# Attention probabilities reach the value products by block transposes and SBUF transfers alone, and keys are read in contiguous blocks

**Profile.** The page is one execution under the profiler, slowest core; times in us unless marked ns, Lnnn a source line. Parts: engine busy times, 40 slices in busy tenths (PEclk is TensorE's granted clock), DMA queues, the critical chain, the costliest instruction groups (busy, mean ns, idle before and its releaser), DMA issues.

```text
span 347.4 us, 5505 instructions; the slowest of 8 cores (342.4 to 347.4 us)
## 1 busy us (share of the span) xinstructions
PE 312.1 (90%) x1742; PEld 246.3 (71%) x1742; DVE 252.3 (73%) x570; ACT 252.0 (73%) x556; POOL 225.4 (65%) x268
## 2 busy tenths in 40 slices
PE   5096899999899989998999999999999999898974
PEld 2065769765866779687967896788677878697953
DVE  3814798796949477787867896688668966977655
ACT  1179973749967678699749975998779776977732
POOL 2469867948783769558845996498829990793400
PEclk9679999999999989999999999999999999999999
DMA  7957650346715703562425542563255223343101
GB/s 198 267 175 149 165 113 2 87 107 149 164 46 115 182 2 112 153 161 62 122 63 151 151 123 68 146 153 108 67 144 167 87 77 93 74 122 98 32 0 62
DMA packets 47342, 39.23 MB, mean 113 GB/s; under 512 B 4560, under 2 KB 36944, under 8 KB 47312
## 3 DMA queue, kind: packets, MB, share of 16 engines
q1 hardware_dynamic: 47168, 38.70, 42.6%
q10 hardware_dynamic: 144, 0.17, 0.4%
HBM read 26.79 MB, written 0.52 MB: 79 GB/s over the span
## 4 chain that ended last, share of the span: by engine, by line
PE 53%; ACT 14%; DVE 9%; SPq 8%; DMA 6%; POOL 4%; issue 4%; ACTq 0%; DVEq 0%; POOLq 0%
PE ring L1378 20%; PE O_ps L1378 10%; PE ring L1383 10%; PE ring L1384 8%; SPq L763 4%; ACT ring L1050 4%; ACT ring L1055 4%; DMA rope_b<-in_mask 3%; PE ring L1535 3%; ACT probs L1010 3%; DMA moved<-probs 2%; SPq L739 2%; ACT PT_high L950 2%; PE ring L1505 1%; DVE Y L1320 1%
## 5 line engine op out<-in xcount | busy, mean ns | idle before, releaser
L1383 PE MATMUL ring<-xnT_high,W 128*128 128x256 f32 (+1 forms) x256 | 89.5, 366 | 10.2 <-ACT ring L1050 3.3
L849 POOL TENSOR_SCALAR W<-landed 128x512 fp32r<-128x512 int32 x80 | 49.5, 618 | 51.4 <-PE ring L1384 43.7
L1384 PE MATMUL ring<-xnT_low,W 128*128 128x256 f32 (+1 forms) x256 | 82.8, 338 | 0.0
L1055 ACT ACTIVATE ring<-ring,ratios 128x256 f32<-128x256 f32 x160 | 63.6, 457 | 6.7 <-PE ring L1384 6.5
L1050 ACT ACTIVATE ring<-ring,ratios 128x512 f32<-128x512 f32 x96 | 60.7, 708 | 10.4 <-PE ring L1384 9.6
L1383 PEld LDWEIGHTS ring<-xnT_high,W 128*128 128x128 f32 x256 | 48.1, 188 | 26.2 <-ACT ring L1050 11.7
L1261 DVE CUSTOM_DVE_ANT_0 probs<-ring,mask_row 128x128 f32<-128x128 f32 (+5 forms) x64 | 48.0, 754 | 23.7 <-PE ring L1378 23.3
L1010 ACT ACTIVATE probs<-probs,negmax 128x128 f32<-128x128 f32 (+5 forms) x64 | 49.8, 779 | 15.9 <-DVE negmax L1261 15.1
L867 POOL TENSOR_TENSOR rope_a<-rope_a,rope_b 128x512 f32<-128x512 f32 x32 | 41.1, 1285 | 21.8 <-DVE rope_b L1247 14.8
L1384 PEld LDWEIGHTS ring<-xnT_low,W 128*128 128x128 f32 x256 | 48.3, 189 | 2.9
L950 ACT ACTIVATE PT_high<-ring 128x512 fp32r<-128x512 f32 (+1 forms) x68 | 29.7, 481 | 22.7 <-PE ring L1535 22.7
(11 more groups left out here) (137 smaller groups left out, 653.4 us busy)
## 6 DMA issues: line engine op xcount, KB each, us to landing
landed<-in_qw_q SPq DMA_DIRECT2D x32, 256.0 KB, 3.8
landed<-in_qw_o SPq DMA_DIRECT2D x32, 256.0 KB, 3.4
moved<-probs SPq DMA_DIRECT2D x112, 64.0 KB, 2.3
R_sb<-rinv_rows SPq DMA_DIRECT2D x64, 64.0 KB, 2.1
probs<-in_x SPq DMA_DIRECT2D x4, 512.0 KB, 7.4
landed<-in_qw_k SPq DMA_DIRECT2D x8, 256.0 KB, 3.5
landed<-in_qw_v SPq DMA_DIRECT2D x8, 256.0 KB, 4.0
landed<-in_w_base_t SPq DMA_DIRECT2D x4, 256.0 KB, 3.5
```

Of the source, the lines that this page charges most:

```text
L849: nc.gpsimd.tensor_scalar(W[:, weight_slot(w), :], landed[:, m % LANDING, 0:HID], -ZERO, 1.0, ALU.add, ALU.mult).then_inc(weight_done, 1)
L1055: done = nc.scalar.activation(bank[:, two(n)], bank[:, two(n)], ACT.Copy, scale=by)
L1383: nc.tensor.matmul(dst, weights, high, start=first, stop=True, skip_group_check=True)
L1384: return nc.tensor.matmul(dst, weights, low, start=False, stop=True, skip_group_check=True)
```

**Starting point.**

| what | value |
|---|---|
| time, median of 3 | 349.1 us (347.11 to 358.7) |
| profiled execution's own time | 349.16 us |
| its span, slowest core | 347.4 us (cores 342.4 to 347.4) |
| PE busy | 312.1 us, 90% |
| DVE busy | 252.3 us, 73% |
| ACT busy | 252.0 us, 73% |
| POOL busy | 225.4 us, 65% |
| DMA | 39.23 MB; first queue 42.6% of 16 engines' span |
| chain that ended last | PE 53%, ACT 14%, DVE 9%, DMA 6%, POOL 4% |

**Computes.**

```python
xn = _layernorm(x)                                   # x: (2, 1024, 512)
q, k, v = (_dequant_matmul(xn, qw, scales) ...)      # 32 query heads, 8 key/value heads, 128 wide
q, k = _apply_rope(q, cos, sin), _apply_rope(k, cos, sin)
scores = jnp.einsum('bhqd,bhkd->bhqk', q, jnp.repeat(k, 4, 1)) / math.sqrt(128)
scores = jnp.where(causal, scores, jnp.finfo(scores.dtype).min)
attn = jax.nn.softmax(scores, axis=-1)
ctx = jnp.einsum('bhqk,bhkd->bhqd', attn, jnp.repeat(v, 4, 1))
...
x = x + _dequant_matmul(ctx, qw_o, scales_o) + ffn(xn)   # ffn: base matrix and two of eight LoRA experts
```

**Patch.** PE turns no probabilities. Every row of every head goes through the squares on DVE (in place in `probs`, now kept with one block for each of the 4 groups of 32 keys in a tile) and through transfers in three groups of rows, (0..3), (4,5) and (6,7). The high part goes to `PT_high` (3 slots); the low part overwrites `moved` where it landed, on POOL for keys 0 to 3 of the second half and on DVE for the rest. The keys are read by the score matmuls in runs of 32 contiguous elements, where before the rows that were moved read them with a stride of 4; V's columns are put in the matching order as V is copied, and the context keeps that order. The context has 3 slots where it had 4. The plan's costs, slacks and start times are new.

```diff
-BANKS, TURNS, LOWS, CONTEXTS, LANDING = 7, 3, 2, 4, 4
+BANKS, PARTS, LANDING = 7, 3, 4
-MOVED = 4
+FIRST_ROW, ROW_STEP, BLOCK = (0, 4), (3 * PIECE, 7 * PIECE), (13 * PIECE, 29 * PIECE)
+MOVES = ((0, 1, 2, 3), (4, 5), (6, 7))
+ON_POOL = 4
...
+        def blocks(ap, c):
+            return ap[:, c * REP * BLOCK[0]:REP * (BLOCK[0] + c * BLOCK[1])].rearrange("p (a n) -> p a n", a=REP)
+        def row(i):
+            at = (i - FIRST_ROW[i // 4]) * ROW_STEP[i // 4]
+            return blocks(probs, i // 4)[:, :, at:at + (i + 1) * PIECE]
+        def moved_rows(c, j):
+            keys, step = slice(j * PIECE, (j + 1) * PIECE), ROW_STEP[c]
+            if j == 4 * c + 3:
+                return blocks(moved, c)[:, :, 3 * step + j * PIECE:3 * step + (j + 1) * PIECE].unsqueeze(2)
+            return blocks(moved, c)[:, :, 0:4 * step].rearrange("p a (t n) -> p a t n", t=4)[:, :, max(0, j - 4 * c):, keys]
...
-            def move_row(u, i):
...
+            def move_rows(u, g):
+                rows, c = MOVES[g], MOVES[g][0] // 4
...
+                    if seen.new(valued, last_value[u - 1, c]):
+                        sp.wait_ge(valued, last_value[u - 1, c])
+                lo = (rows[0] - FIRST_ROW[c]) * ROW_STEP[c]
+                hi = (rows[-1] - FIRST_ROW[c]) * ROW_STEP[c] + (rows[-1] + 1) * PIECE
+                for a in range(REP):
+                    sp.dma_start(blocks(moved, c)[:, a, lo:hi].bitcast(f32),
+                                 blocks(probs, c)[32 * a:32 * (a + 1), :, lo:hi]).then_inc(rows_moved[g], 16)
...
+            def part_high(u, c, j):
...
+                copy(of_tiles(PT_high[:, slot % PARTS, :], c, j), moved_rows(c, j).bitcast(f32)).then_inc(part_high_done, 1)
...
+            def part_low(u, c, j):
...
+                high, low = of_tiles(PT_high[:, slot_of[u, c, j] % PARTS, :], c, j), moved_rows(c, j)
+                nc.vector.tensor_tensor(out=low, in0=low.bitcast(f32), in1=high.bitcast(f32), op=ALU.subtract).then_inc(part_low_done, 1)
...
             def turn_squares(u, i):
-                nc.vector.transpose(row_squares(i), row_squares(i)).then_inc(squared, 1)
+                nc.vector.transpose(row(i), row(i)).then_inc(squared, 1)
...
             def scores(u, i):
-                for lo, hi in ((0, min(n, HALF)), (HALF, n)):
-                    if hi > lo:
-                        keys = K_high[:, u % 2, lo:hi], K_low[:, u % 2, lo:hi]
-                        if i >= 4 and lo == 0 and moved_tiles(u):
-                            keys = [ap.rearrange("p (j k b) -> p b j k", j=MOVED, b=4) for ap in keys]
-                        mm = product(ps[:, lo:hi], [(queries, keys)])
+                keys = [ap[:, u % 2, 0:n].rearrange("p (j b k) -> p b j k", j=i + 1, b=REP) for ap in (K_high, K_low)]
+                some = REP if i < 4 else 2
+                for b in range(0, REP, some):
+                    mm = product(ps[:, b * n // REP:(b + some) * n // REP], [(queries, [ap[:, b:b + some] for ap in keys])])
...
-            def turn(u, c, j):
-                for q in range(max(0, j - 4 * c), 4):
-                    at = prob_at[4 * c + q] + j * P
-                    mm = nc.tensor.transpose(place(step)[:, q * P:(q + 1) * P], probs[:, at:at + P], ident[:, :])
```

More of the change, by code:

```diff
@@ L34, with move_of, moves_of, pool_lows @@
 GROUPS = 4
[L37 to L59, removed]
+def move_of(i):
+    return next(g for g, rows in enumerate(MOVES) if i in rows)
+def moves_of(c, j):
+    return [g for g, rows in enumerate(MOVES) if rows[0] // 4 == c and rows[-1] >= j]
+def pool_lows(c, j):
+    return c == 1 and j < ON_POOL
+WHEN = {"turn_x": (-2.96, -2.617), "lora": (-2.541, 0.41), "base": (-1.257, 0.214), "first_k": (-2.197, -1.984),
+        "k": (-2.036, -1.221), "first_q": (-1.445, -0.109), "q": (-0.874, -0.74), "scores0": (-0.225, 0.393),
+        "scores1": (-0.112, 0.162), "turn0": (-1.068, -0.13), "turn1": (0.378, 1.615), "values0": (-0.277, 0.655),
+        "values1": (0.633, 0.944), "output": (1.593, 2.132), "late_output": (1.976, 1.977), "last_output": (0.081, 0.315),
+        "first_v": (-0.966, 0.555), "v": (-0.672, -0.59), "turn_v": (-0.748, -0.461), "finish": (7.91, 8.202)}
+WEIGHTS = {"k": -1.344, "q": -1.837, "o": 0.886, "v": -0.806, "ar": -3.308, "b": -1.191, "first_k": -3.582, "first_v": -0.826}
+LAST_OUTPUT = (1, 1, 1)
 def spread(steps, lo, hi):
@@ L87, in tensor_classes @@
         put("S", [("scores", u, i) for i in range(4)], *when("scores0"))
[L88 to L92, removed]
+        put("S", [("scores", u, i) for i in range(4, NT)], *when("scores1"))
+        put("V", [("values", u, 0, j) for j in range(4)], *when("values0"))
+        put("V", [("values", u, 1, j) for j in range(NT)], *when("values1"))
         chains = [(p, n, e) for p in range(2) for e in range(2) for n in range(2)] if u + 1 < NKV else LAST_CHAINS
@@ L112, in seconds @@
     if kind == "scores":
-        return 3 * sum(max(0.109, 0.4435e-3 * n) for n in (min(step[2] + 1, 4) * P, (step[2] - 3) * P) if n > 0)
+        return (0.28, 0.352, 0.526, 0.7, 0.89, 1.06, 1.24, 1.4)[step[2]]
     if kind == "values":
[L115 to L118, removed]
@@ L122 @@
[L122 to L126, removed]
@@ L127 @@
[L127 to L135, removed]
+        return (0.7, 0.527, 0.352, 0.282)[max(0, step[3] - 4 * step[2])]
@@ new lines @@
+RESCALES = {"k": (0.57, 0.68), "v": (0.57, 0.67), "q": (0.71, 0.82), "output": (0.72, 0.82)}
+TERMS = {"k": (2.3, 2.28), "q": (2.66, 2.67)}
+WEIGHT, LINEAR = (0.7, 0.63), (1.96, 2.0)
+WAKES = {"PE": 0.045, "ACT": 0.024, "DVE": 0.06, "POOL": 0.1, "SP": 0.017}
+STALLED, DRAINS = 0.082, 0.17
+ISSUES = {"move": 2.58, "sums": 2.58, "load": 0.5, "x_own": 0.5, "store": 0.4}
+ALONE = {"move": 4.4, "sums": 4.1, "k": 3.5, "v": 3.3, "q": 3.1, "o": 3.1, "a": 3.5, "b": 2.8, "x_own": 3.7, "store": 2.2}
+QUEUED = {"move": 2.2, "sums": 0.6, "k": 1.3, "v": 1.3, "q": 0.95, "o": 0.9, "a": 1.8, "b": 0.7, "x_own": 1.4, "store": 0.3}
@@ new lines @@
+FIRST_LANDINGS = (13.8, 15.0, 17.3)
+FIRST_ISSUED = 14.6
+TURNED = ("turn_v", "turn_x", "turn_hidden")
+AHEAD, SPARE = 22.52, 0
+SLACK = {"square": -12.08, "part": 0.19, "part_low": 3.65, "pool_low": 7.24, "ratios": -40.67, "stats": 8.74, "scale": 47.52,
+         "normalise": 15.16, "gather": 8.2, "logits": -10.13, "routing": 3.13, "lora_read": -2.08, "high": 7.82, "low": 6.95,
+         "max": 7.05, "exp": -1.34, "inverse": 18.74, "norm": 52.56, "rescale": 5.12, "terms": 3.71, "sum": -0.56, "split": -11.28,
+         "read": -12.38, "vt": -15.85, "turn_v": 5.79, "context": -20.3, "context_low": 6.98, "weight": 7.97, "first_weight": -2.16}
@@ L162, in plan @@
         t += seconds(s)
-    turns = [s for _, s in classes["T"]]
-    turn_at = {s: n for n, s in enumerate(turns)}
+    parts = [s for _, s in classes["V"]]
+    part_at = {s: n for n, s in enumerate(parts)}
     rotations = [(u, w, c) for u in range(NKV) for w in "kq" for c in range(2)]
@@ L193, in awaited @@
             out = [("split", u, "k", c) for c in range(i // 4 + 1)] + [("split", u, "q", p) for p in range(2)]
[L194 to L198, removed]
+            return out
         if kind == "values":
@@ L201, in awaited @@
             n = half_at[u, c]
-            part = ("low", "turn", u, c, j) if ("turn", u, c, j) in turn_at else ("moved_low", u, j)
-            return [part, ("low", "turn_v", u, j // 4)] + ([("norm", *halves[n - 1])] if n and j == value_tiles(u, c)[0] else [])
+            return [("part_low", *at), ("low", "turn_v", u, j // 4)] + ([("norm", *halves[n - 1])] if n and j == 0 else [])
         if kind == "output":
@@ L259, in awaited @@
         if kind == "move":
[L260 to L266, removed]
+            u, g = at
+            return [("square", u, i) for i in MOVES[g]] + ([("values", u - 1, g > 0, 7 if g else 3)] if u else [])
+        if kind == "part":
+            u, c, j = at
+            n = part_at["values", u, c, j]
+            return [("move", u, g) for g in moves_of(c, j)] + ([parts[n - PARTS]] if n >= PARTS else [])
+        if kind == "part_low":
+            return [("part", *at)]
         if kind == "context":
-            n = half_at[tuple(at)]
-            before = [("output", at[0] - 2, 1, 1, 1)] if n >= CONTEXTS else [("lora_a", 1)] if n < 2 else [("base", 1)]
+            u, c = at
+            before = ([("output", u - 1, *LAST_OUTPUT)] if u else [("base", 1)]) if c else [("output", u - 2, *LAST_OUTPUT)] if u >= 2 else [("lora_a", 1)]
             return [("norm", *at)] + before
@@ L321, in wanted @@
             u, i = at
-            return at_us["turn", u, i // 4, i // 4 * 4] - SLACK[kind]
-        if kind in ("moved", "moved_low"):
-            return at_us["values", at[0], 1, at[1]] - SLACK[kind]
+            return at_us["values", u, i // 4, 0] - SLACK[kind]
+        if kind in ("part", "part_low"):
+            return at_us["values", *at] - SLACK["pool_low" if kind == "part_low" and pool_lows(*at[1:]) else kind]
```

(73 more changed lines are left out.)

201 lines of the change are left out of this document (94 added, 107 removed).

**Estimate beforehand.** The prediction took PE to bound the kernel before and DVE, at 30.5 us a head, after. 349 us less 18 for seven heads plus 3 for the last gave about 333 us, range 323 to 343.

**Effect.** Change in run time: +6.8%.

The changed kernel takes 371.7 us (median of 4 runs, 369.9 to 372.2), the kernel before 348.1 us in the same comparison: a ratio of 1.068, 95% interval 1.061 to 1.075. It is slower by 6.8%, where the prediction had it faster by over 4%. Ratios leave out slow runs, such as one of 358.7 us of the kernel before.

The account below looks back on a forecast made before the run.

Parts of the forecast that it names:

- PE sets the pace before: Steady part of the kernel before: PE bounds it, busy 137.6 of 140 us, 34 of a head's 34.6 us.
- PE loses its transposes and the stride, 4.5 us a head: PE, each head: 20 transposes go, about 1.8 us; contiguous keys for 12 score matmuls save 2.7 us; PE falls to 29.5.
- DVE's squares come to 6.2 us a head: DVE, each head: squares grow from 4 times 0.705 us to eight rows with 36 tiles, some 6.2 us.
- DVE takes the bound from PE: Steady part after the change: DVE gains 3.4 us, reaching 30.5 us a head against PE's 29.5, and sets the pace.
- The low parts stay with DVE at 0.68 us of a full tile: Low parts of turned tiles on DVE: read from SBUF now, still 0.68 us for a full tile.
- Transfers of several hundred KB a head more, which DMA at 0.43 has room for: Transfers in each head: two more of several hundred KB in flight, which DMA at 0.43 has room for.
- 32 us a head in place of 34.6: Steady heads: four close, coupled engines fill none of them, so 32 us a head against 34.6; seven heads give 18 us.
- The last head pays 3 us at the end: Last head: its turning goes before and through transfers at the chain's end, where nothing hides them, costing 3 us.
- The rival that was named: Single-buffered chains: DVE and transfers stall PE 4 us a head and more; 350 us. Chances: 0.10 within 2%, 0.04 slower.

**Why the prediction was wrong.**

**The main cause.** The change sends all probabilities through three groups of four SBUF transfers a head, of 208 to 240 KB each (2.6 MB a head), where it had been four groups of four 64 KB transfers (1.0 MB, and none in the last head). A group takes 6.0 to 7.5 us from its first issue to its last landing, where most had taken 4.0 to 4.4. ACT, PE and DVE work in a fixed order that was planned for 4.4 us, so ACT stands before the high parts (25.6 us in eight waits) and PE behind ACT. With only a quarter of the bytes moved from the second head on and every issue kept, the kernel took 351.7 us instead of 371.7, and ACT's waits for landings fell to 4.6 us. That is 20 of the 23.6 us by which the kernel after is slower than the one before.

**The second cause.** The low parts on DVE now read both sources from SBUF and share with GpSimd: 64 of them are busy 49.9 us in place of about 31. With these replaced by block transposes of the same size, the time fell from 371.7 to 362.5 us; together with the quarter of the bytes it fell to 334.2 us, 4.9% faster than the kernel before. The two cost more together (11.7% of the time before) than apart (5.5% and 2.7%), so each hides a part of the other.

Those 334.2 us lie next to the predicted 333, but that is in part luck: with both costs taken out a head took 30.7 us (from the third to the sixth), less than the 32 of the prediction, and the last two heads took 7.6 us more than before, where the prediction added 3 us for the last head.

Step by step:

- "PE sets the pace before": right, but not by much. With one line of the kernel before changed so that its score matmuls read keys in contiguous runs, PE was busy 12.6 us less and the kernel took 340.5 us instead of 348.2: after some 8 us something else sets the pace.
- "PE loses its transposes and the stride, 4.5 us a head": the mechanism was right, since the first products of the scores, 512 columns wide, went from a mean of 548 to 418 ns with contiguous keys, and the others from 0.46 us between starts to 0.23. Its worth in time was over-sized: 12 matmuls in each of seven heads at 0.225 us are 19 us, while PE's busy time fell by those 12.6 us and the time by 7.7 us. What the 20 transposes alone are worth was not run. And in the kernel after, PE is slowed again by its own waits: from 176 to 181 us, after 3.34 us of idling, its granted clock was 0.50 (1.2 GHz), and over 150 to 290 us it was 0.93, where it was 1.00 before.
- "DVE's squares come to 6.2 us a head": right, 48.7 us for eight heads. "DVE takes the bound from PE": wrong for this kernel, where DVE was busy 123.8 of 140 us; with a quarter of the bytes it was 137.9 of 140.
- "The low parts stay with DVE at 0.68 us of a full tile": wrong, the term was mis-sized. They took 0.81 us on average for 512 elements and 0.69 us for 128, 19 us over the run more than by the old prices. The 45 that mostly overlap with GpSimd took 0.94 us on average; the 16 that hardly do took 0.48 us, shape by shape the old prices. The Trainium skill says on its page "SBUF — State Buffer", in the section "Who interferes with whom", that a DVE instruction with two SBUF inputs contends with a GpSimd instruction that reads SBUF, and one with at most one such input doesn't, outside the 2-port modes. The traces agree: in the kernel before, where the low parts had one source in PSUM, they took 0.28 to 0.68 us by shape, beside GpSimd or not, and the block transposes that took their place took 0.30 to 0.70 us by shape, beside GpSimd or not.
- "Transfers of several hundred KB a head more, which DMA at 0.43 has room for": this is the step that failed most. It gave the transfers no time at all, and it misjudged them: the groups a head fell from four to three, and the bytes rose by 1.6 MB. The mean share of the DMA engines was the wrong row to read. What counts is the time from a group's first issue to its last landing, because the next step of the same head waits for it and the fixed order put nothing into the gap. It grew by 2 to 3.5 us for three groups a head, at a DMA share of only 0.59, and the eight waits of ACT (25.6 us) all end at a landing.
- "32 us a head in place of 34.6": wrong. From the third to the sixth head, a head took 35.8 us before and 36.1 us after. It took 32.9 us with a quarter of the bytes, and 30.7 us with the low parts replaced as well.
- "The last head pays 3 us at the end": right in sign, far too small. The last two heads took 15 us more (57.7 against 42.8 us). The transfers' size is the smaller part of that: with a quarter of the bytes they took 53.4 us, with the low parts replaced as well 50.4. What the other 7.6 us are is not shown.
- The rival that was named, stalls along each head's chain of transfers that eat PE's whole gain, came nearest, but it was priced at 350 us and with a small chance, for want of a price for the low parts and for the landing. It blamed the single buffering of probabilities and moved tiles, and that part is not shown: the stalls in the trace are waits of ACT for the same head's rows. SyncE's queue did wait for value products to free the moved tiles, 18.6 us in three waits, but still 14.3 us in three waits with a quarter of the bytes; no run had a second buffer.

What stays open: how much of the 20 us is the longer landing by itself and how much is less traffic for the weights' transfers, which land sooner as well with a quarter of the bytes (3.3 against 4.0 us for those of q; 3.8 in the kernel before). TensorE's clock has a part in it that wasn't separated: the granted clock from 150 to 290 us was 0.93 in the kernel after and 1.00 with a quarter of the bytes. A plan with the true landing time gave 363.6 us and cut ACT's wait to 7.8 us, so the order is about 8 us of it; no third order was tried. And 10 us less of squares on DVE took only 0.5 us from the time (with a quarter of the bytes 2.3 us), so DVE's load as such isn't the cause, though DVE is busy in 138 of 140 us with a quarter of the bytes.

**What to carry to other kernels.**

When work moves from one engine to a transfer, price the round trip of that transfer at its new size (first issue to last landing, plus the engine step on either side), and see what each in-order engine does in the meantime; the mean share of the DMA engines (0.43 before, 0.59 after) showed nothing of it here. When an operand moves from PSUM to SBUF, the same instruction has another price if it then has two SBUF sources beside a busy GpSimd. And where a fixed order comes from a plan, compare the plan's prices with the trace first: here a landing of 4.4 us in the plan was 6.0 to 7.5 us on the chip.

**What the runs showed of the hardware.**

- A DVE subtraction of 128 elements with two SBUF sources took 0.28 us alone and up to 1.37 us beside GpSimd; GpSimd's own sums of 512 elements went up to 1.79 us from 1.29. With block transposes in their place, none of GpSimd's took over 1.35 us.
- TensorE reads a moving operand in runs of 32 contiguous fp32 elements at full pace (0.23 us from start to start for 512 columns), and with a stride of 4 elements at half of it (0.46 us).
- After 3.34 us without work TensorE ran some 5 us at a granted clock of 0.50, which is 1.2 GHz: matmuls of 512 columns started every 0.43 us. From 182 to 190 us, at a granted clock of 1.00 (2.4 GHz), they started every 0.23 us.
- Four SBUF transfers of 52 to 60 KB are mostly issued in 2.44 us and land 3.9 to 4.0 us after the first issue; four of 208 to 240 KB need 3.0 to 4.0 us of issue alone and land after 6.0 to 7.5 us. One alone of that size landed after 3.0 to 3.6 us.
